# Products of zeros in TensorE's waits, and cross-attention as one sequence, in a decoder layer

### Which function is being tuned?

```python
x = x + cross_attention(layernorm(x), ctx)   # x: 32 x 32 x 512, ctx: 32 x 257 x 128, 16 heads, rotary keys
x = x + self_attention(layernorm(x))         # 16 heads, 4 key heads, 32 positions, sink-window mask
x = x + routed_ffn(layernorm(x))             # 8 experts, each token's best 2, silu(x w0) * (x w1), then wo

def cross_attention(hidden_q, kv_c):
    q_big = einsum("bshk,hkq->bshq", hidden_q @ Wq.T, w_kc_q)
    kv_rope = kv_c * cos + rotate_half(kv_c) * sin
    scores = einsum("bhsr,bhlr->bhsl", q_big @ W_qr, kv_rope @ W_kr)
    ctx_c = softmax(scores) @ kv_rope
    return einsum("bhsd,hkd->bshk", ctx_c, w_kc_kv).reshape(...) @ Wo.T
```

### What does the change do?

A function issues a number of float32r products of a zero tile with itself (128x128 by 128x512) into an idle bank. `prepare` issues 11 before its first transposes and 8 before its first `m2`, and has seven ring banks instead of eight; `project_context` 26 before its steps and 10 before the main loop; `self_attention` 14 at its start and 3 in front of each `xT` from the third on; `moe` 14 at its start, one after each tile's transposes, and 10, 22, 12 and 18 around the ranks and row tables. In cross-attention the last two batches of a group move into the first two steps of the next group, and the four groups' queries stand alone between them. The last key's weights are stored transposed, so that VectorE reads them contiguously.

```diff
+def keep_busy(nc, bank, zeros, count):
+
+    for _ in range(count):
+        nc.tensor.matmul(bank[:, 0:BANK], zeros[:, 0:P], zeros[:, 0:BANK], start=True, stop=True)
...
 prepare
-        NB = 8
+        zeros = ctx.enter_context(nc.sbuf_tensor("p_zeros", [P, BANK], F32R))
+        NB = 7
+        idle_bank = ctx.enter_context(nc.psum_tensor("p_idle_bank", [P, BANK], F32))
...
+                nc.vector.memset(zeros[:, :].bitcast(F32), 0.0).then_inc(idle_set, 1)
                 for s in steps:
...
             def _(pe):
+                pe.wait_ge(idle_set, 1)
+                keep_busy(nc, idle_bank, zeros, 11)
                 pe.wait_ge(ident_in, 16)
                 for s in steps:
                     if s not in job:
                         continue
+                    if s == ("m2", 0):
+                        keep_busy(nc, idle_bank, zeros, 8)
...
 cross_attention
             for b in range(GB):
-                if b >= LAG:
-                    steps += probs(i, b - LAG)
+                n = GB * i + b
+                if n >= LAG:
+                    steps += probs(*divmod(n - LAG, GB))
                 steps += [("sc", i, b)]
                 if more and b < SLOTS:
                     steps += [("qr", i + 1, b)]
-                if b >= LAG:
-                    steps += [("av", i, b - LAG)]
+                if n >= LAG:
+                    steps += [("av", *divmod(n - LAG, GB))]
...
-            a, z = GB - LAG, GB - 1
             if more:
-                steps += probs(i, a) + queries(i + 1, 0) + [("qr", i + 1, PAIRS - 2), ("av", i, a)] + queries(i + 1, 1)
-                steps += [("qr", i + 1, PAIRS - 1)] + probs(i, z) + queries(i + 1, 2) + [("av", i, z)] + queries(i + 1, 3)
-            else:
-                steps += probs(i, a) + [("av", i, a)] + probs(i, z) + [("av", i, z)]
+                steps += queries(i + 1, 0) + [("qr", i + 1, PAIRS - 2)] + queries(i + 1, 1) + [("qr", i + 1, PAIRS - 1)]
+                steps += queries(i + 1, 2) + queries(i + 1, 3)
+        for b in range(GB - LAG, GB):
+            steps += probs(SG - 1, b) + [("av", SG - 1, b)]
...
-                    sp.dma_start(sh.end_dram[n], end[:, u]).then_inc(end_out[u], 16)
+                    sp.dma_start(sh.end_dram[n].rearrange("g p -> p g"), end[:, u], allow_slow_non_contiguous=True).then_inc(end_out[u], 16)
...
-                    row = sh.end_dram[n].rearrange("p g -> (p g)").unsqueeze(0).to_broadcast([P, 4 * P])
+                    row = sh.end_dram[n].rearrange("g p -> (g p)").unsqueeze(0).to_broadcast([P, 4 * P])
...
-                        nc.vector.scalar_tensor_tensor(
-                            out[n % OUTS].rearrange("p (g h s) -> p g h s", g=4, h=4),
-                            end_all[:, n % BUFS].rearrange("p (h s g) -> p g h s", h=4, g=4), sh.lastT[:, n:n + 1],
-                            bank[:, :].rearrange("p (g h s) -> p g h s", g=4, h=4), ALU.mult, ALU.add).then_inc(free, 1)
+                        nc.vector.scalar_tensor_tensor(out[n % OUTS], end_all[:, n % BUFS], sh.lastT[:, n:n + 1], bank[:, :],
+                                                       ALU.mult, ALU.add).then_inc(free, 1)
...
 project_context
+        zeros, idle_set = c_lo[:, 1, 0:BANK // P].rearrange("p h t -> p (h t)"), sem("idle_set")
...
+                nc.gpsimd.memset(zeros.bitcast(F32), 0.0).then_inc(idle_set, 1)
...
                 pe.sem_inc(acc_ready, 2)
+                pe.wait_ge(idle_set, 1)
+                keep_busy(nc, acc[1], zeros, 26)
                 for s in steps:
...
                     mm.then_inc(ready, 1)
+                keep_busy(nc, acc[1], zeros, 9)
+                nc.tensor.matmul(acc[1][:, 0:BANK], zeros[:, 0:P], zeros, start=True, stop=True).then_inc(idled, 1)
                 pe.wait_ge(free, len(steps))
...
 self_attention
+                pe.wait_ge(idle_set, 1)
+                keep_busy(nc, score[0], zeros, 14)
                 for s in steps:
+                    if s[0] == "xT" and s[1] >= 2:
+                        keep_busy(nc, score[0], zeros, 3)
...
 moe
+                pe.wait_ge(idle_set, 1)
+                keep_busy(nc, row_bank, zeros, 14)
                 pe.wait_ge(const_in, 48)
                 for t in range(NT):
...
                     mm.then_inc(turned, 1)
+                    keep_busy(nc, row_bank, zeros, 1)
                     if t >= 1:
                         logits(t - 1)
                 logits(NT - 1)
                 pe.wait_ge(ones_done, 1)
+                keep_busy(nc, row_bank, zeros, 10)
                 rank(0)
+                keep_busy(nc, row_bank, zeros, 22)
                 to_rows(0)
                 rank(1)
                 nc.tensor.matmul(total[:, 0:E], ones[:, :], earlier[:, NT], start=True, stop=True).then_inc(counted, 1)
+                keep_busy(nc, up[3], zeros, 12)
                 to_rows(1).then_inc(ids_ready, 1)
+                keep_busy(nc, up[3], zeros, 18)
                 xT(0)
...
-        sh.end_dram = nc.dram_tensor("last_key_weights", (B, P, 4), F32, kind="Internal").ap()
+        sh.end_dram = nc.dram_tensor("last_key_weights", (B, 4, P), F32, kind="Internal").ap()
```

More of the change, by code:

```diff
@@ L165, in prepare @@
         ready, hi_done, free, kcqT_done = sem("ready"), sem("hi"), sem("free"), sem("kcqT_done")
-        xn_done, dve_chain, last_done = (sem(n) for n in ("xn_done", "dve_chain", "last_done"))
+        xn_done, dve_chain, last_done, idle_set = (sem(n) for n in ("xn_done", "dve_chain", "last_done", "idle_set"))
         def keyless(g):
@@ L442, in queries @@
             return [("qp", i, jj, e) for jj in quads for e in range(2)]
-        def late_ranks(i):
-            return queries(i, 0) + [("qr", i, PAIRS - 2), ("qr", i, PAIRS - 1)] + queries(i, 1)
         def keys(i, k):
@@ L740, in project_context @@
         acc = [ctx.enter_context(nc.psum_tensor(f"o_acc{n}", [P, BANK], F32)) for n in range(2)]
+        idled = sem("idled")
         wo_in, kckv_in, x_in = [sem(f"wo_in{g}") for g in range(H // HG)], sem("kckv_in"), sem("x_in")
@@ L822, in _ @@
                 dve.wait_ge(c_lo_done, 2 + 1)
+                dve.wait_ge(idled, 1)
                 with dve.Fori(0, NT // 2 - 1) as i:
@@ L899, in self_attention @@
         score_ready, turned, shifted, exp_done, soft = (sem(n) for n in ("score_ready", "turned", "shifted", "exp_done", "soft"))
+        zeros, idle_set = o_lo[:, G - 1, 0:BANK], sem("idle_set")
         def qk_weights(j):
@@ L1192, in moe @@
         lg, rk, total, row_bank = hT_bank, [xT_bank, up[0]], up[1], y_bank
-        const_in, ones_done = sem("const_in"), sem("ones_done")
+        const_in, ones_done, idle_set = sem("const_in"), sem("ones_done"), sem("idle_set")
+        zeros = xT_lo[:, :, :].rearrange("p c t -> p (c t)")
         raw_in, hi_done, lo_done = ([sem(f"{n}{p}") for p in range(PIECES)] for n in ("raw_in", "hi_done", "lo_done"))
```

### Where does the old version spend its time?

How to read it: one execution, slowest core, us unless ns; L and a number is a source line. 1 busy time by engine, 2 the same in 40 slices (tenths; PEclk the granted TensorE clock), 3 DMA queues, 4 the chain that set the end, 5 groups by cost and what they waited for, 6 DMA issues and landing times. The chain is left out here.

```text
span 1135.0 us, 15725 instructions
## 1 busy us (share of the span) xinstructions
PE 1025.6 (90%) x5747; PEld 859.0 (76%) x5748; DVE 602.9 (53%) x1022; ACT 387.8 (34%) x734; POOL 335.0 (30%) x256
## 2 busy tenths in 40 slices
PE   7999999986699969999999987667999999999995
PEld 7988888875468857878787876656888888888884
DVE  2647787885543334473736466441266545557361
ACT  2346666664232121120202111331255425344240
POOL 0238685842010000000000000342254552556261
PEclk9999999999799988999999999568999999999999
DMA  9413433323742131101011001932156653666200
GB/s 331 127 38 84 108 92 107 99 69 105 280 162 87 37 121 47 39 27 37 22 47 38 1 1 31 390 120 107 40 180 209 204 193 117 207 224 233 84 23 15
DMA packets 76148, 127.23 MB, mean 112 GB/s; under 512 B 12375, under 2 KB 25399, under 8 KB 75072
## 3 DMA queue, kind: packets, MB, share of 16 engines
q1 hardware_dynamic: 70176, 111.84, 29.7%
q0 software_dynamic: 4880, 12.59, 3.4%
q10 hardware_dynamic: 1040, 2.10, 0.5%
HBM read 112.03 MB, written 17.89 MB: 114 GB/s over the span
## 5 line engine op out<-in xcount | busy, mean ns | idle before, releaser
L64 PE MATMUL f_up<-f_w_hi,f_xT_lo 128*128 128x512 f32 x320 | 129.5, 405 | 1.4 <-DVE f_xT_lo L59 1.4
L66 PE MATMUL f_up<-f_w_hi,f_xT_hi 128*128 128x512 f32 x320 | 125.8, 393 | 0.0
L65 PE MATMUL f_up<-f_w_lo,f_xT_hi 128*128 128x512 f32 x320 | 125.6, 392 | 0.0
L1231 POOL TENSOR_TENSOR f_w_lo<-f_raw,f_w_hi 128x2048 fp32r<-128x2048 f32 x19 | 101.5, 5368 | 56.4 <-ACT f_w_hi L1329 56.4
L1329 ACT CAST f_w_hi<-f_raw 128x2048 fp32r<-128x2048 f32 x48 | 91.8, 1916 | 35.4 <-PE f_up L66 18.4
L1231 DVE TENSOR_TENSOR f_w_lo<-f_raw,f_w_hi 128x1024 fp32r<-128x1024 f32 (+1 forms) x57 | 99.8, 1781 | 3.1 <-issue 1.9
L954 POOL COPY s_v<-s_v_all 128x1024 f32<-128x1024 f32 x4 | 4.2, 1042 | 322.1 <-PE s_ring L66 322.1
L597 ACT ACTIVATE x_attn<-x_score,x_negmax 128x257 f32<-128x257 f32 x128 | 59.0, 475 | 49.5 <-DVE x_negmax L625 49.4
L59 DVE TENSOR_TENSOR f_hT_lo<-f_hT,f_hT_hi 128x512 fp32r<-128x512 f32 x40 | 27.6, 691 | 90.1 <-ACT f_hT_hi L1343 90.1
L1343 ACT CAST f_hT_hi<-f_hT 128x512 fp32r<-128x512 f32 x40 | 23.5, 587 | 140.5 <-PE f_hT L1577 140.5
L64 PEld LDWEIGHTS f_up<-f_w_hi,f_xT_lo 128*128 128x128 f32 x320 | 60.8, 190 | 13.2 <-DVE f_xT_lo L59 1.8
(11 more groups left out here) (281 smaller groups left out, 2533.2 us busy)
## 6 DMA issues: line engine op xcount, KB each, us to landing
f_raw<-in_w SPq DMA_DIRECT2D x32, 1024.0 KB, 5.0
f_raw<-in_ffn_wo SPq DMA_DIRECT2D x16, 1024.0 KB, 7.6
x_end_all<-last_key_weights SPq DMA_DIRECT2D x32, 256.0 KB, 3.4
o_raw<-ctx_out SPq DMA_DIRECT2D x8, 1024.0 KB, 4.8
ctx_out<-ctx_tile SPq DMA_DIRECT2D x22, 256.0 KB, 3.9
p_wq<-in_Wq SPq DMA_DIRECT2D x4, 1024.0 KB, 10.1
x_raw<-in_ctx SPq DMA_DIRECT2D x32, 128.0 KB, 3.2
o_wo<-in_Wo SPq DMA_DIRECT2D x4, 1024.0 KB, 10.0
```

What stands on the lines that cost most here:

```text
L64: nc.tensor.matmul(out, lhs_lo, rhs_hi, start=first, stop=False)
L65: nc.tensor.matmul(out, lhs_hi, rhs_lo, start=False, stop=False)
L66: return nc.tensor.matmul(out, lhs_hi, rhs_hi, start=False, stop=last)
L1231: return engine.tensor_tensor(w_lo[:, p, at], raw[:, p, at], w_hi[:, p, at].bitcast(F32), ALU.subtract)
```

### How fast was the old version?

| | |
|---|---|
| median of 3 executions | 1131.27 us (1125.94 to 1131.32) |
| the profiled execution | 1136.73 us, span 1135.0 us |
| TensorE busy | 1025.6 us (90%) |
| VectorE, ScalarE, GpSimd busy | 602.9, 387.8, 335.0 us |
| granted TensorE clock, mean | 0.954 |

### What was predicted before the run?

TensorE, busy for 90% of the span, was taken to bound nearly all of the kernel; 12 + 1 + 5 + 4 + 4 + 9 = 35 us of 1131 gave 1097 us, between 1082 and 1116 us in 8 of 10 cases.

### Faster or slower?

The edit cost 14.6% of the run time.

| | median us | of the kernel before, 95% interval |
|---|---|---|
| before | 1131.3 (1125.94 to 1135.37) | |
| changed kernel | 1296.54 (1291.05 to 1300.19) | 1.146 (1.140 to 1.152) |

The change makes the kernel 14.6% slower. The profiled execution has a span of 1294.7 us, against 1135.0. First the slices of the page; one is now 32.4 us.

The account below looks back on a forecast made before the run.

Parts of the forecast that it names:

- TensorE is the limit there: Cross-attention: TensorE sets the pace, so removed group boundaries and VectorE's shorter step give perhaps 5 us.
- strongest way to no gain: Small-piece stores stall VectorE 1 us more in 32 batches, clock falls between zeros: about 1135 us; same 0.04, slower 0.03.
- VectorE's step from 1145 ns to 0.69 us: Cross-attention: VectorE's last step of a batch, read contiguously instead of strided, falls from 1145 ns to about 0.69 us.
- 12 us in the first stage: First stage: at full TensorE pace the loads become the limit and it ends near 45 us instead of 59; 12 us taken.
- TensorE's pace is raised before real work starts: First stage: products of zeros while the first weights travel raise TensorE from half pace, held for some 35 us.
- 1 us at the start of cross-attention: Start of cross-attention: a gain of 1 us, counted beside the first stage's 12 us.
- 4, 4 and 9 us in projection, self-attention and routing: Later stages: pieces behind waits halve at full pace, gaining 4 us in projection, 4 in self-attention, 9 in routing.
- 5 us for the one sequence: Cross-attention: removed group boundaries, together with VectorE's shorter step, give perhaps 5 us.

### Why was the prediction wrong?

It forecast 1097 us and faster with a chance of 0.93; the kernel took 1296.54. (Its gains add up to 35 us, which gives 1096; the slip bears on nothing.)

**The main cause is the new store of the last key's weights.** Each batch stores 2 KB to memory and reads it back before VectorE can finish the batch. Turned round, so that VectorE may read contiguously, the store goes out as 512 pieces of 4 bytes instead of 128 of 16, and lands after 10.3 us instead of 3.2. With this alone put back the kernel took 1131.29 us, 0.998 of before (0.995 to 1.002); with this alone added to the kernel before it took 1341.8; with 256 pieces of 8 bytes and the same contiguous read the landing was 5.8 us and the time 1175.41.

**The step that failed: "TensorE is the limit there", and with it a slower store at no cost.** The prediction's sum gave cross-attention a gain of 5 us and counted nothing for the store. It had the mechanism only as its strongest way to no gain, with VectorE stalling 1 us more in each of 32 batches, and gave that little chance. The loss was 159.5 / 32 = 5.0 us a batch, and VectorE's waits for the weights that come back rose from 11.3 us to 190.8, by 5.6 us a batch. With that, not TensorE but the chain of store, landing and read set the pace. Sending the store ahead of the wait did not help (1300.73 us): the read right behind it then landed after 8.6 us.

The trace of before could have given the size, apart from the landing itself. One queue, SyncE's, sends the store, waits until it has landed, sends the read, and does the same for the next batch. Between the first and the last of the 32 stores it waited 68.3 us for other things, 2.1 us a batch: that was its slack. Any landing longer by more than this stretches every batch, and 10.3 - 3.2 - 2.1 = 5.0 us is what was measured (with 256 pieces the same sum gives 0.5 us and 1.4 was measured). How much longer the landing becomes could not be read from one size of piece, so four times the pieces called for a wide range, not for 1 us.

The Trainium skill, "DMA: Bandwidth & Descriptors", section "Why small descriptors are slow (HBM only)", says that each packet carries a fixed overhead of about three cycles and each DMA operation 32 bytes of descriptor. The landings for 128, 256 and 512 pieces agree in direction, but most of the growth comes when no packet moves any more (last section), which such an overhead does not cover; the page gives no price for pieces this small.

**VectorE's step from 1145 ns to 0.69 us:** right, 746 ns. It is 0.4 us of an engine that was not the limit, bought with 7 us of a transfer that became it.

**12 us in the first stage:** nothing came in the changed kernel, where cross-attention began at 60.75 us, against 60.84 before. The step "TensorE's pace is raised before real work starts" held; that it stays up did not. With the zeros alone the granted clock was full at 20 to 30 us and 0.50 (1.2 GHz) from 40 to 55, and cross-attention began at 61.07 us. There TensorE came to the transposes of the third of four weight groups at 28.39 us instead of 37.99, gave up 1.7 of these 9.6 us up to those of the fourth (37.88 instead of 45.80) as it waited for VectorE's tiles, lost the clock behind these waits, and paid the rest back at half pace: the next 32 products took 6.93 us instead of 3.68. With the store in 256 pieces, and the same code in the first stage, the clock was full again by 45 us and cross-attention began at 55.53. So in one execution not quite half of the forecast gain came; in the others the clock's course, which differs over the same code, took it away.

**1 us at the start of cross-attention:** it came. With the zeros alone the first store goes out 22.8 us after the stage's first product, and 24.3 us before.

**4, 4 and 9 us in projection, self-attention and routing:** the pieces halved as forecast, but other engines and loads set most of the ends, and 1.7, 0 and 1.9 us came. All of the following is read from the trace of the kernel with the zeros alone. In projection 26 zeros last until 294.40 us and delay the first transposes, which began at 292.13; the main loop gains 88.9 - 87.2 = 1.7 us. In self-attention VectorE can't go on until a mask has landed, and the start to the first product of v is 25.1 us as before. In routing ScalarE waits for a weight load:

```profile
419.39 0.69 DVE L59 TENSOR_TENSOR s_xT_lo<-s_ring,s_xT_hi 128x512 fp32r<-128x512 f32 x1 [6.96 <-DMA s_mask<-in_mask]
```

```profile
719.37 1.90 ACT L1354 CAST f_w_hi<-f_raw 128x2048 fp32r<-128x2048 f32 x1 [4.11 <-DMA f_raw<-in_w]
```

Routing's transposes go twice as fast, run into that load, and the first expert's product comes 55.4 - 53.5 = 1.9 us earlier after the end of self-attention. All zeros together gave 2.6 us of span in one profile and 0.999 (0.996 to 1.003) in the times. The prediction halved busy times and didn't ask, stage by stage, which transfer ends next.

**5 us for the one sequence:** not resolved. Zeros and sequence with the old store took 0.998 of before, zeros alone 0.999, and the two intervals overlap. In the profiles the 32 stores span 187.1 us with the sequence and 191.4 without it.

### What carries over to other kernels?

A layout that makes an engine's read contiguous must be paid for where the bytes are turned: count the pieces of the transfer, and if a step of every batch waits for its landing, compare that landing with the slack of the queue that waits for it, its other waits in a batch, before anything else. A busy engine at half clock is worth speeding up only as far as the next load or engine allows, so follow each stage one wait further; and zeros hold the clock only in the waits that they fill, and here, in the first stage, not in every execution.

### What did the runs show of the hardware?

A store of 2 KB lands after 3.2, 5.8 and 10.3 us in 128, 256 and 512 pieces of 16, 8 and 4 bytes (medians of 32). In the last case most of the delay comes when no packet moves any more. This is the view of the transfers of the changed kernel from 195.8 to 207 us, where a store goes out at 196.32; a digit is the busy share, in tenths, of 0.28 us:

```profile
DMA  0099633899999630000000000000000000000000
...
last_key_weights<-x_end SPq DMA_DIRECT2D x1, 2.0 KB, 9.9
```

The last packets of this window are recorded near 200.0 us, and the landing is at 206.2 (196.32 + 9.9): 6.2 us without a packet. One store each, read the same way, gives some 0.4 us behind 128 pieces (in the kernel before, sent at 169.51, last packets near 171.9, landing 2.8 us after the sending) and 1.7 us behind 256 (sent at 212.18, last packets near 215.8, landing after 5.3 us). So the packets are done 2.4, 3.6 and 3.7 us after the sending, and from 256 to 512 pieces it is the wait behind them that grows. The Trainium skill, "DMA: Bandwidth & Descriptors", section "Anatomy of one DMA — SWDGE (gpsimd) path", says of DMAs that GpSimd issues that the completion waits until the last byte is confirmed in the target memory, and that this can be surprisingly long, above all into HBM. The store here is issued by SyncE; its 6.2 us fit that account, but why the wait grows with the number of pieces no run shows.

Other transfers near such a store land late as well: a read sent half a microsecond behind it after 8.6 us, instead of 4.5 behind one that had landed (3.4 before the change), and the stores of the ten outputs x_more_out, 256 KB each and sent half a microsecond ahead of it, after 9.0 us instead of 4.5.

The granted clock of TensorE takes different courses over the same instructions: with the same zeros in the first stage it was 1.00 (2.4 GHz) at 20 to 25 us with the zeros alone and 0.50 (1.2 GHz) with the old store put back, and TensorE was busy for all of these 5 us in both. In both it had fallen after TensorE had waited for weights from 12 us on, for 2.26 and 2.33 us. Float32 products of 64 columns and float32 transposes ran at 0.50 with TensorE busy all the time from 40 to 55 us in the one and from 16 to 35 us in the other.
